# Keeping transposed rows in SBUF: stacks filled by SBUF-to-SBUF transfers instead of through DRAM, and an earlier issue of the weights' load

## The chip, the cores and the metric

One Trainium2 chip, one core. The metric is the device time of one execution in microseconds. Smaller is better. The kernel runs five engines: TensorE (PE), VectorE (DVE), ScalarE (ACT), GpSimd (POOL) and SyncE (SP), which here issues nearly all transfers.

## What is computed

The input x has 4 batches of 1024 rows of 128 channels. First comes an attention with 16 heads in which queries and keys are the same 8 channels per head of the normalised x, and the values are the whole normalised row; then a mixture of 8 experts with two chosen per row.

```python
x = L0_attn_x                                             # (4, 1024, 128)
y = layernorm(x)
q = y.reshape(b, t, 16, 8).transpose(0, 2, 1, 3)
attn = softmax(einsum('bhtk,bhsk->bhts', q, q) / sqrt(8))
o = einsum('bhts,bsc->bhtc', attn, y)                     # every head: all 128 channels
x = x + layernorm(o.transpose(0, 2, 1, 3).reshape(b, t, 16 * 128) @ weight)
x = x + layernorm(ffn(layernorm(x)))                      # layer norms, a 128x128 mix, 8 experts, top 2
```

## The kernel before

Products are made of float32 numbers split into a high and a low part, and the parts are multiplied separately. The kernel has a start, an attention stage and a tail with the experts.

**Start.** Batch by batch x is loaded, normalised by DVE and ACT into xn (the tile acc), transposed by PE, and its transpose split into xt_hi (ACT, L882) and xt_lo (DVE, L1074); the plain rows are split into xn_hi (ACT, L888) and xn_lo (POOL, `low_rows`, L504). These parts of batches 0 to 3 lie in tiles that are used otherwise later (L162 to L165): e_hi[3], the four `staged` tiles, stack_l[1], stack_r[1] and the two value tiles. PE begins the attention only when all four batches are transposed (L622 to L625).

**Attention.** A pair of heads is one unit; 16 iterations (`it`) of two pairs (`par` 0 and 1) run through 4 batches, 4 iterations each. The scores of a pair are multiplied out of two stacks of 128 partitions, stack_l and stack_r, in which the 8 channels of each head stand as interleaved or repeated high and low rows, so that a matmul over 32 partitions adds up hi*hi, hi*lo, lo*hi and lo*lo. There are two buffers of each, one per `par`. SP fills them (`load_stacks`) when PE has made the last scores of the pair that used them before (`scores_ready`). Before the change the source is xt_dram, where SP stored every transposed row in four parts (`store_transposes`); a load is six transfers. The values of a new batch are read from xn_dram (`load_values`), where `store_rows_of_x` put them.

A pair has 8 groups (`k`). For a group PE makes the scores three groups ahead (L639), ACT the exponentials (L947, into e_full) and three quarters of the high part (L953, into a ring of 4 e_hi tiles), DVE the other quarter (L1198) and the low part (L1208, into e_lo), and PE the weighted sums with the values (L677 and L684). ACT's exponential of a group waits for DVE's low part two groups before, as e_full has two buffers. PE multiplies a pair's result by the head's weights (`project`, L699) during the next pair, and DVE adds it to acc (L1100).

**Weights.** `fold_weights` (POOL) waits for w_all and w_last (which stands in ctx_t), subtracts one from the other (L513), lets DVE sum the result (L1201, at slot 2 of the first iteration; a slot is a group counted through both pairs), scales that sum (L515), subtracts it (L517) and sets a column (L520); `more_constants` then clears acc and writes the constants that DVE needs at slot 11. Before the change, SP's order ahead of the loop is: x, three small loads, the first pair's rows of batch 0 to DRAM, wait, first stack, the rest of batch 0 and all of batch 3 to DRAM, wait for them, second stack, weights, copy of the values, batches 1 and 2 to DRAM. `first_parts_stored` holds ACT and DVE before group 3, since e_hi[3] held the transposes of batch 0.

Of the kernel before, what the change touches and what calls it, by code (L numbers as in the profile page):

```python
# [4 lines left out]
F32 = mybir.dt.float32  # L5
F32R = mybir.dt.float32r
# [21 lines left out]
ROW_LAST = 7  # L28
# [18 lines left out]
NEND = len(END)  # L47
RING = 4
AHEAD = 3
PARTS = 4  # L50
NSTACK = 16 * 6
NVAL = 16 * 2
NSTORE = 16 * 6

E = 8
TOPK = 2
# [17 lines left out]
def need(eng, sem, value):  # L74

    if isinstance(value, int) and value <= 0:
        return
    eng.wait_ge(sem, value)


def build(nc, x, w_attn, attn_wt, gate_wt, gu_w, down_w, ln_cols, out):
# [4 lines left out]
    with ctx:  # L86
        def dram(name, shape):
            return nc.dram_tensor(name, shape, F32)
# [7 lines left out]
        def sem(name):  # L96
            return ctx.enter_context(nc.semaphore(name))


        xt_dram = dram("xt_dram", [NB, PPB, 2, PARTS, HS, T])  # L100
        xn_dram = dram("xn_dram", [NB, 2, P, TB * C])
        zn_dram = dram("zn_dram", [NB * T, C])

# [40 lines left out]
        asb = lambda name, shape, dt=F32: sb(name, shape, dt, attn_scope)  # L144
# [4 lines left out]
        w_all = asb("w_all", [P, H, C])  # L149
# [6 lines left out]
        ctx_t = asb("ctx_t", [P, 2, 2, HALF])  # L156


        staged = [asb(f"staged{i}", [P, 4, HALF], F32R) for i in range(4)]
        halves = lambda t: t[:].rearrange("p (a t) -> p a t", t=HALF)  # L160
        val_halves = lambda t: t[:].rearrange("p (a n) c -> p a (n c)", a=2)
        xt_hi = [e_hi[RING - 1][:, 0:2, :], staged[0][:, 0:2, :], staged[2][:, 0:2, :], halves(stack_l[1])]  # L162
        xt_lo = [e_hi[RING - 1][:, 2:4, :], staged[0][:, 2:4, :], staged[2][:, 2:4, :], halves(stack_r[1])]
        xn_hi = [val_halves(val_hi[0]), staged[1][:, 0:2, :], staged[3][:, 0:2, :], val_halves(val_hi[1])]
        xn_lo = [val_halves(val_lo[0]), staged[1][:, 2:4, :], staged[3][:, 2:4, :], val_halves(val_lo[1])]  # L165
        xn = acc
        w_last = ctx_t[:].rearrange("p a b (m n) -> p (a b m) n", n=C)
        by_rows = lambda t: t.rearrange("p a (n c) -> p (a n) c", c=C)
# [71 lines left out]
        xt_lo_ready = sem("xt_lo_ready")  # L240
        xn_hi_ready = sem("xn_hi_ready")
        xn_lo_ready = sem("xn_lo_ready")
        first_stored = sem("first_stored")
        parts_stored = [sem(f"parts_stored{b}") for b in range(NB)]
        stack_loaded = [sem(f"stack_loaded{i}") for i in range(2)]
        val_loaded = [sem(f"val_loaded{i}") for i in range(2)]
# [84 lines left out]
            for it in range(end, ITERS):  # L331
                iteration(it, it)

        def first_parts_stored(eng):

            eng.wait_ge(first_stored, 16 * PARTS)
            eng.wait_ge(parts_stored[0], 16 * PARTS)

        def item(it, low, lag):


            return it - lag if low >= lag else None
# [25 lines left out]
        def _(sp):  # L368
# [7 lines left out]
            def store_transposes(b, pairs, stored):  # L376

                sp.wait_ge(xt_hi_ready, b + 1)
                sp.wait_ge(xt_lo_ready, b + 1)
                for part, xt in enumerate((xt_hi, xt_lo, xt_lo, xt_hi)):  # L380
                    sp.dma_start(xt_dram[b, pairs, :, part].rearrange("p h k t -> (p h) k t"),  # L381
                                 xt[b][pairs.start * 2 * HS:pairs.stop * 2 * HS].bitcast(F32)).then_inc(stored, 16)

            def store_rows_of_x(b):
                sp.wait_ge(xn_hi_ready, b + 1)
                sp.wait_ge(xn_lo_ready, b + 1)
                for part, rows_part in enumerate((xn_hi, xn_lo)):
                    sp.dma_start(xn_dram[b, part], rows_part[b].bitcast(F32)).then_inc(parts_stored[b], 16)

            def load_stacks(it, par):  # L390


                parts = xt_dram[:].rearrange("b p h a k t -> (b p) h a k t")[bass.ds(it * 2 + par, 1)]
                for dup in range(2):
                    for head in range(2):
                        row = 64 * dup + 32 * head
                        hi_lo = parts[:, head, 0:2].rearrange("g a k t -> g (a k) t")
                        sp.dma_start(stack_l[par][row:row + 32, :].bitcast(F32),
                                     hi_lo.to_broadcast([2, 2 * HS, T])).then_inc(stack_loaded[par], 16)
                    sp.dma_start(stack_r[par][64 * dup:64 * dup + 64, :].bitcast(F32),  # L400
                                 parts.rearrange("g h a k t -> (g h a k) t")).then_inc(stack_loaded[par], 16)

            def load_values(b, par):
                for part, val in enumerate((val_hi, val_lo)):
                    sp.dma_start(val[par][:].rearrange("p n c -> p (n c)").bitcast(F32), xn_dram[b, part]).then_inc(val_loaded[par], 16)

            store_transposes(0, slice(0, 1), first_stored)
            sp.wait_ge(first_stored, 16 * PARTS)
            load_stacks(0, 0)
            store_transposes(0, slice(1, PPB), parts_stored[0])  # L410
            store_transposes(NB - 1, slice(0, PPB), parts_stored[NB - 1])
            store_rows_of_x(NB - 1)
            sp.wait_ge(parts_stored[0], 16 * PARTS)
            sp.wait_ge(parts_stored[NB - 1], NSTORE)
            load_stacks(0, 1)
            sp.dma_start(w_all[:], w_attn).then_inc(w_loaded, 16)
            sp.dma_start(w_last, w_attn[C - 1:C].to_broadcast([P, H, C])).then_inc(w_loaded, 16)
            sp.wait_ge(xn_hi_ready, 1)
# [3 lines left out]
            for b in range(1, NB - 1):  # L422
                store_transposes(b, slice(0, PPB), parts_stored[b])
                store_rows_of_x(b)
            for b in range(1, NB - 1):
                sp.wait_ge(parts_stored[b], NSTORE)

            def store_rows(m):

# [4 lines left out]
            def iteration(it, low, new_batch=None):  # L434
                for par in range(2):

                    need(sp, scores_ready, 16 * (it - 1) + 8 * par + 8)
                    load_stacks(it, par)
                    if new_batch:
                        need(sp, pv_done, 16 * (it - 1) + 8 * par + 8)  # L440
                        load_values(new_batch, par)
                if (m := item(it, low, ROW_LAST)) is not None:
                    store_rows(m)

            with sp.Fori(1, IPB) as it:
                iteration(it, 1)
            for b in range(1, NB):
                iteration(b * IPB, b * IPB, new_batch=b)
                if b * IPB + 1 < ROW_LAST:
                    for it in range(b * IPB + 1, b * IPB + IPB):  # L450
                        iteration(it, it)
                else:
                    with sp.Fori(b * IPB + 1, b * IPB + IPB) as it:
                        iteration(it, ROW_LAST)
            store_rows(ITERS - ROW_LAST)


# [414 lines left out]
        def _(act):  # L872
# [66 lines left out]
            def iteration(it, low):  # L939
                for par in range(2):  # L940
                    prev = (it, 0) if par else (it - 1, 1)
                    for k in range(GROUPS):
                        g = 16 * it + 8 * par + k

                        need(act, split_done, g - 1)
                        need(act, scores_ready, g + 1)
                        act.activation(e_full[:, k % 2], ps_s[:], ACT.Exp, scale=SCALE).then_inc(exp_done, 1)  # L947
                        if low == 0 and par == 0 and k == RING - 1:
                            first_parts_stored(act)

# [82 lines left out]
        def _(dve):  # L1033
# [149 lines left out]
            def iteration(it, low):  # L1183
                for slot in range(2 * GROUPS):
# [4 lines left out]
                    if low == 0 and slot == RING - 1:  # L1189
                        first_parts_stored(dve)  # L1190
                    if low == 0 and slot == GROUPS + AHEAD:

                        dve.wait_ge(const_ready, CONSTS)
# [2 lines left out]

                    need(dve, pv_done, g - RING + 1)
                    dve.tensor_copy(hi[:, ACT_UNITS:, :], full[:, ACT_UNITS:, :]).then_inc(hi_dve, 1)  # L1198
                    if low == 0 and slot == 2:
                        dve.wait_ge(w_less_last, 1)  # L1200
                        dve.tensor_reduce(w_mean[:], w_all[:], AXX, ALU.add).then_inc(w_summed, 1)  # L1201
                    if slot == 6 and (m := item(it, low, 4)) is not None:
# [219 lines left out]
```

## Time and profile before

| what | us |
|---|---|
| median of 3 runs | 1453.17 (1453.08 to 1453.54) |
| profiled execution, its own time | 1452.4 |
| span of that execution | 1450.7 |
| PE busy | 1247.0 (86%) |
| DVE busy | 1112.7 (77%) |
| ACT busy | 1104.8 (76%) |
| POOL busy | 306.6 (21%) |

The profile divides the span into 40 slices of 36 us and gives the busy tenths of each engine; a timeline gives single instructions with the idle time ahead of them and what ended it in square brackets. SPq is SP's issue of a transfer, not the transfer. The attention stage reaches from about 40 us to 1115 us, the tail from there to the end.

### The profile page before, as it was taken

Reading aid. Unit: us, or ns where it says so; the run is one execution under the profiler, and the core shown is the slowest. Engines: PE = TensorE matmul, PEld = TensorE weight load, DVE = VectorE, ACT = ScalarE, POOL = GpSimd, SP = SyncE. Lnnn points to the kernel's source line nnn. Section 1 sums busy time; section 2 is a strip of 40 time slices with the busy share of each in tenths; the row PEclk is TensorE's granted clock in tenths of the full one; section 3 lists DMA queues with packets and bytes.
Section 4 is the critical chain, followed back from the end, with each engine's and each line's share of the span. In section 5 each row is a group of like instructions: output and inputs, shape, how many; then the busy total and the mean of one; then the engine's idle time right before and its main releaser. Section 6 shows DMA issues by size and latency. Waiting matters only on the chain.

```text
span 1450.7 us, 22117 instructions
## 1 busy us (share of the span) xinstructions
PE 1247.0 (86%) x6759; PEld 954.1 (66%) x6760; DVE 1112.7 (77%) x2023; ACT 1104.8 (76%) x1004; POOL 306.6 (21%) x321
## 2 busy tenths in 40 slices
PE   2359999999999999999999999999996428999980
PEld 1237777777777777777777677777775316888870
DVE  6168888888888988888888888888888884344438
ACT  4359898999898989898888889898883325666645
POOL 5050000000101101010101101010101545666654
PEclk9879999999999999999999999999998558999995
DMA  5641110122011112211111121110102201111115
GB/s 148 216 182 36 30 29 29 38 70 66 30 30 30 30 49 64 66 36 29 33 29 33 58 70 42 34 37 30 33 5 87 109 1 37 47 45 47 45 52 159
DMA packets 41277, 81.27 MB, mean 56 GB/s; under 512 B 5040, under 2 KB 25648, under 8 KB 40720
## 3 DMA queue, kind: packets, MB, share of 16 engines
q1 hardware_dynamic: 36688, 71.38, 15.9%
q0 software_dynamic: 4544, 9.32, 2.3%
q8 instruction: 24, 0.39, 0.1%
q14 instruction: 21, 0.17, 0.0%
HBM read 59.25 MB, written 20.38 MB: 55 GB/s over the span
## 4 chain that ended last, share of the span: by engine, by line
PE 63%; DVE 14%; issue 9%; ACT 6%; DMA 3%; SPq 2%; POOL 1%; DVEq 1%; ACTq 0%
PE ps_acc L677 26%; PE ps_acc L684 12%; PE ps_s L858 7%; PE ps_s L639 5%; DVE acc L1100 5%; PE ps_acc L699 4%; PE ps_acc L846 4%; ACT e_full L947 3%; PE ps_acc L839 2%; ACT e_hi L953 2%; DMA ctx_t<-w_attn 1%; DVE e_hi L1198 1%; SPq L381 1%; DMA xn_dram<-val_lo 1%; DVE tile_hot L1328 1%
## 5 line engine op out<-in xcount | busy, mean ns | idle before, releaser
L1208 DVE TENSOR_TENSOR e_lo<-e_full,e_hi 128x2048 fp32r<-128x2048 f32 x256 | 586.9, 2293 | 100.7 <-ACT e_hi L953 95.1
L947 ACT ACTIVATE e_full<-ps_s 128x2048 f32<-128x2048 f32 x256 | 481.3, 1880 | 138.0 <-PE ps_s L639 99.8
L677 PE MATMUL ps_acc<-e_hi,val_hi 128*128 128x512 f32 x1024 | 432.0, 422 | 24.0 <-DVE acc L1100 23.9
L677 PE MATMUL ps_acc<-e_hi,val_lo 128*128 128x512 f32 x1024 | 405.5, 396 | 0.0
L953 ACT ACTIVATE e_hi<-e_full 128x1536 fp32r<-128x1536 f32 x256 | 380.9, 1488 | 10.1
L684 PE MATMUL ps_acc<-e_lo,val_hi 128*128 128x512 f32 x1024 | 279.2, 394 | 0.0
L677 PEld LDWEIGHTS ps_acc<-e_hi,val_hi 128*128 128x128 f32 x1024 | 193.3, 189 | 117.3 <-issue 46.5
L684 PEld LDWEIGHTS ps_acc<-e_lo,val_hi 128*128 128x128 f32 x1024 | 193.0, 188 | 45.6
L677 PEld LDWEIGHTS ps_acc<-e_hi,val_lo 128*128 128x128 f32 x1024 | 194.0, 189 | 34.6
L639 PE MATMUL ps_s<-stack_r,stack_l 32*128 32x512 f32 x1024 | 131.3, 501 | 48.7 <-ACT e_full L947 39.2
L1100 DVE SCALAR_TENSOR_TENSOR acc<-ps_acc,z_inv,acc 128x128 f32 (+1 forms) x496 | 139.7, 345 | 11.9 <-DVE z_inv L1093 8.3
L1198 DVE CAST e_hi<-e_full 128x512 fp32r<-128x512 f32 x256 | 112.3, 439 | 29.2 <-ACT e_full L947 15.7
L639 PEld LDWEIGHTS ps_s<-stack_r,stack_l 32*128 32x128 f32 x1024 | 49.6, 183 | 127.4 <-issue 73.4
L558 POOL TENSOR_TENSOR var_res<-mv_res,eps_rows 128x2 f32<-128x2 f32 x24 | 6.0, 250 | 565.6 <-DVE mv_res L1115 565.6
L699 PEld LDWEIGHTS ps_acc<-w_all,ctx_t 128*128 128x128 f32 x992 | 120.3, 191 | 5.2
L699 PE MATMUL ps_acc<-w_all,ctx_t 128*128 (+1 forms) x992 | 120.7, 275 | 0.0
L1370 DVE TENSOR_TENSOR rows_lo<-zn,rows_hi 128x128 fp32r<-128x128 f32 x71 | 20.8, 292 | 115.7 <-ACT rows_hi L1009 115.7
L1009 ACT ACTIVATE zn<-ps_acc,ln_sb 128x128 f32<-128x128 f32 x71 | 32.5, 457 | 80.1 <-PE ps_acc L866 80.1
L599 POOL DMA_INDIRECT back_dram<-zn,row_of x71 | 69.9, 985 | 48.2 <-DVE zn L1375 44.0
L846 PE MATMUL ps_acc<-down_sb,gu_raw 128*128 x568 | 75.1, 275 | 0.0
L595 POOL DMA_INDIRECT zn<-zn_dram,token_of x71 | 68.8, 970 | 27.8 <-PE ps_acc L866 20.4
L909 ACT ACTIVATE ctx_t<-ps_acc 128x1024 f32<-128x1024 f32 x64 | 64.4, 1007 | 10.5 <-PE ps_acc L684 10.5
(194 smaller groups left out, 1188.2 us busy)
## 6 DMA issues: line engine op xcount, KB each, us to landing
stack_l<-xt_dram SPq DMA_DIRECT2D x128, 128.0 KB
stack_r<-xt_dram SPq DMA_DIRECT2D x64, 256.0 KB
xt_dram<-staged SPq DMA_DIRECT2D x8, 512.0 KB, 9.4
gu_raw<-gu_w SPq DMA_DIRECT2D x1, 4096.0 KB, 13.0
val_hi<-xn_dram SPq DMA_DIRECT2D x6, 512.0 KB, 3.5
val_lo<-xn_dram SPq DMA_DIRECT2D x6, 512.0 KB, 4.6
x_sb<-x SPq DMA_DIRECT2D x4, 512.0 KB, 5.8
xn_dram<-staged SPq DMA_DIRECT2D x4, 512.0 KB, 13.7
```

What stands on the lines that cost most here:

```text
L599: pool.indirect_dma_start(back_dram[:], bass.IndirectOffsetOnAxis(row_of[:, n:n + 1], 0), y_sb[n % UNROLL], None).then_inc(y_stored[n % UN ...
L639: last = pe.matmul(ps_s[:, u, :], stack_l[par][32 * u:32 * u + 32, s * P:(s + 1) * P], stack_r[par][32 * u:32 * u + 32, half * HALF:(half ...
L677: pe.matmul(ps_acc[half][:, head, :], v[par][:, s, :], e_hi[k % RING][:, u, :], start=(i == 0 and head not in begun), stop=False)
L684: last = pe.matmul(ps_acc[half][:, head, :], val_hi[par][:, s, :], e_lo[k % RING][:, u, :], start=False, stop=(i == 3 and u >= 2))
L699: last = pe.matmul(ps_acc[1][:, head, n * P:(n + 1) * P], ctx_t[:, head, half, n * P:(n + 1) * P], head_weights(it, par, head), start=True ...
L846: last = pe.matmul(ps_y[s % 2], inner_t[s % 2][:, n * P:(n + 1) * P], down_sb[:, bass.ds(down_e, 1), n, :].rearrange("p a c -> p (a c)"), ...
L858: last = pe.matmul(ps_gu[s % 2][:, part, :], row[s], w[:, bass.ds(gu_e, 1), cols].rearrange("p a f -> p (a f)"), start=(n == 0), stop=(n = ...
L947: act.activation(e_full[:, k % 2], ps_s[:], ACT.Exp, scale=SCALE).then_inc(exp_done, 1)
L953: act.activation(e_hi[k % RING][:, 0:ACT_UNITS, :], e_full[:, k % 2, 0:ACT_UNITS, :], ACT.Copy).then_inc(hi_act, 1)
L1100: ins = dve.scalar_tensor_tensor(rows_sum, ps[:, head, n * P:(n + 1) * P], z_inv[:, head, half * 4 + n:half * 4 + n + 1], rows_sum, ALU.mu ...
L1198: dve.tensor_copy(hi[:, ACT_UNITS:, :], full[:, ACT_UNITS:, :]).then_inc(hi_dve, 1)
L1208: dve.tensor_tensor(lo[:], full, hi[:], ALU.subtract).then_inc(split_done, 1)
```

## The change

Transposed rows get tiles of their own in SBUF, `xt[b][part]`, eight tiles of 128 x 1024, in the room of the four `staged` tiles; xt_dram and `store_transposes` go. A stack is filled by 16 transfers out of these tiles, each of 16 neighbouring partitions into every fourth partition of one half of a stack. The weights' two loads are issued right behind the loads of x. The plain rows of batches 1 and 2 now wait for their store in e_hi[2] and e_hi[3], and those of batch 3 in the second value tiles as before; `staging_free` makes ACT and DVE wait for these stores before groups 2 and 3. The sum over the weights moves from slot 2 to slot 4 of DVE. SP's loop over the iterations is written out. The main parts of the diff:

```diff
-PARTS = 4
-NSTACK = 16 * 6
+DUPS, QUADS = 2, 4
+L_PARTS, R_PARTS = (0, 1, 0, 1), (0, 0, 1, 1)
+NSTACK = 16 * DUPS * 2 * QUADS
...
-        staged = [asb(f"staged{i}", [P, 4, HALF], F32R) for i in range(4)]
+        xt = [[asb(f"xt{b}_{part}", [P, T], F32R) for part in range(2)] for b in range(NB)]
...
+        xt_hi, xt_lo = ([halves(xt[b][part]) for b in range(NB)] for part in range(2))
+        xn_hi = [val_halves(val_hi[0]), e_hi[RING - 2][:, 0:2, :], e_hi[RING - 1][:, 0:2, :], val_halves(val_hi[1])]
...
+        def staging_free(eng, k):
+
+            if k in (RING - 2, RING - 1):
+                eng.wait_ge(parts_stored[k - RING + 3], NVAL)
...
+            sp.dma_start(w_all[:], w_attn).then_inc(w_loaded, 16)
+            sp.dma_start(w_last, w_attn[C - 1:C].to_broadcast([P, H, C])).then_inc(w_loaded, 16)
...
-                parts = xt_dram[:].rearrange("b p h a k t -> (b p) h a k t")[bass.ds(it * 2 + par, 1)]
-                for dup in range(2):
-                    for head in range(2):
-                        row = 64 * dup + 32 * head
-                        hi_lo = parts[:, head, 0:2].rearrange("g a k t -> g (a k) t")
-                        sp.dma_start(stack_l[par][row:row + 32, :].bitcast(F32),
-                                     hi_lo.to_broadcast([2, 2 * HS, T])).then_inc(stack_loaded[par], 16)
-                    sp.dma_start(stack_r[par][64 * dup:64 * dup + 64, :].bitcast(F32),
-                                 parts.rearrange("g h a k t -> (g h a k) t")).then_inc(stack_loaded[par], 16)
+                b, first = it // IPB, (it % IPB * 2 + par) * 2 * HS
+                for dup in range(DUPS):
+                    for stack, parts in ((stack_l, L_PARTS), (stack_r, R_PARTS)):
+                        for q, part in enumerate(parts):
+                            sp.dma_start(stack[par][64 * dup + q:64 * dup + 64:QUADS, :].bitcast(F32),
+                                         xt[b][part][first:first + 2 * HS, :].bitcast(F32)).then_inc(stack_loaded[par], 16)
...
-            store_transposes(0, slice(0, 1), first_stored)
-            sp.wait_ge(first_stored, 16 * PARTS)
+            sp.wait_ge(xt_hi_ready, 1)
+            sp.wait_ge(xt_lo_ready, 1)
             load_stacks(0, 0)
-            store_transposes(0, slice(1, PPB), parts_stored[0])
-            store_transposes(NB - 1, slice(0, PPB), parts_stored[NB - 1])
-            store_rows_of_x(NB - 1)
-            sp.wait_ge(parts_stored[0], 16 * PARTS)
-            sp.wait_ge(parts_stored[NB - 1], NSTORE)
             load_stacks(0, 1)
-            sp.dma_start(w_all[:], w_attn).then_inc(w_loaded, 16)
-            sp.dma_start(w_last, w_attn[C - 1:C].to_broadcast([P, H, C])).then_inc(w_loaded, 16)
-            sp.wait_ge(xn_hi_ready, 1)
+            for b in (1, 2, 3):
+                store_rows_of_x(b)
+            sp.wait_ge(parts_stored[NB - 1], NVAL)
             sp.wait_ge(xn_lo_ready, 1)
...
-                        if low == 0 and par == 0 and k == RING - 1:
-                            first_parts_stored(act)
+                        if low == 0 and par == 0:
+                            staging_free(act, k)
...
-                    if low == 0 and slot == 2:
+                    if low == 0 and slot == 4:
                         dve.wait_ge(w_less_last, 1)
                         dve.tensor_reduce(w_mean[:], w_all[:], AXX, ALU.add).then_inc(w_summed, 1)
```

## Rows read from the trace of the kernel before

**Rows 1.** The page, busy tenths of TensorE in 40 slices of the span.

```profile
PE   2359999999999999999999999999996428999980
```

**Rows 2.** Stretches: us, busy of PE, PEld, DVE, ACT, POOL, granted clock, DMA share, GB/s.

```profile
10.00:12.00 2.00, 0.88 (x5) 0.91 (x5) 1.97 (x11) 1.91 (x4) 1.33 (x1) 1.00 0.01 4
...
36.00:38.00 2.00, 0.00 (x0) 0.00 (x0) 0.00 (x0) 0.00 (x0) 0.00 (x0) 1.00 0.99 340
...
90.00:92.00 2.00, 2.00 (x6) 1.52 (x6) 2.00 (x1) 2.00 (x2) 2.00 (x1) 0.50 0.13 53
...
200.00:300.00 100.00, 99.17 (x512) 72.76 (x511) 82.94 (x106) 91.56 (x60) 0.00 (x0) 1.00 0.11 35
```

**Rows 3.** Waits of the span: us in total, times, longest us.

```profile
ACT e_full L947 <- DVE e_lo L1208: 36.0, 2, 33.9
```

**Rows 4.** The chain that ended last, 0 to 140 us: start us, us, what.

```profile
40.86 12.05 DMA xn_dram<-val_lo
...
57.75 20.04 DMA ctx_t<-w_attn
...
77.86 4.50 POOL w_all L513
```

**Rows 5.** Timeline of 0 to 40 us: start us, us, engine, line, operation [idle before].

```profile
15.46 2.85 SPq L381 DMA_DIRECT2D xt_dram<-e_hi  x4
...
23.96 0.55 SPq L400 DMA_DIRECT2D stack_r<-xt_dram  x1
...
28.34 2.33 POOL L504 TENSOR_TENSOR val_lo<-acc,val_hi 128x1016 fp32r<-128x1016 f32 x1 [1.76 <-ACT val_hi L888]
...
30.29 1.23 DVE L1074 TENSOR_TENSOR stack_r<-ps_acc,stack_l 128x1024 fp32r<-128x1024 f32 x1 [1.98 <-ACT stack_l L882]
...
38.76 0.80 PE L639 MATMUL ps_s<-stack_r,stack_l 32*128 32x512 f32 x4 [9.56 <-DMA stack_r<-xt_dram]
38.91 1.90 SPq L388 DMA_DIRECT2D xn_dram<-val_hi  x1
39.66 1.88 ACT L947 ACTIVATE e_full<-ps_s 128x2048 f32<-128x2048 f32 x1 [9.41 <-PE ps_s L639]
```

**Rows 6.** Timeline of 40 to 100 us, all engines.

```profile
48.13 1.48 ACT L953 ACTIVATE e_hi<-e_full 128x1536 fp32r<-128x1536 f32 x1
...
48.89 0.80 PE L677 MATMUL ps_acc<-e_hi,val_hi 128*128 128x512 f32 x1
...
54.30 0.61 PE L639 MATMUL ps_s<-stack_r,stack_l 32*128 32x512 f32 x4
...
82.39 2.29 DVE L1201 TENSOR_REDUCE w_mean<-w_all 128x16 f32<-128x2048 f32 x1 [33.32 <-POOL w_all L513]
...
87.34 5.66 POOL L517 TENSOR_TENSOR w_all<-w_all,w_mean 128x2048 f32<-128x2048 f32 x1
...
88.83 0.80 PE L639 MATMUL ps_s<-stack_r,stack_l 32*128 32x512 f32 x4 [30.95 <-ACT e_full L947]
89.45 3.84 DVE L1198 CAST e_hi<-e_full 128x512 fp32r<-128x512 f32 x1
```

**Rows 7.** Timeline of TensorE alone: scores 6 to 9 of the first pair.

```profile
93.71 0.50 PE L639 MATMUL ps_s<-stack_r,stack_l 32*128 32x512 f32 x4
...
97.58 0.51 PE L639 MATMUL ps_s<-stack_r,stack_l 32*128 32x512 f32 x4 [0.40 <-ACT e_full L947]
...
101.88 0.51 PE L639 MATMUL ps_s<-stack_r,stack_l 32*128 32x512 f32 x4 [0.82 <-ACT e_full L947]
...
105.30 0.51 PE L639 MATMUL ps_s<-stack_r,stack_l 32*128 32x512 f32 x4
```

**Rows 8.** Timeline of SP: the loads of two stacks and one of values.

```profile
98.30 1.68 SPq L398 DMA_DIRECT2D stack_l<-xt_dram  x2
...
130.11 1.49 SPq L398 DMA_DIRECT2D stack_l<-xt_dram  x2
...
299.53 0.33 SPq L405 DMA_DIRECT2D val_hi<-xn_dram  x1
```

**Rows 9.** The page, DMA issues: count, KB each, median us to landing.

```profile
out<-x_sb SPq DMA_DIRECT2D x4, 256.0 KB, 2.4
```

More of the change, by code:

```diff
@@ L49 @@
 AHEAD = 3
-PARTS = 4
-NSTACK = 16 * 6
+DUPS, QUADS = 2, 4
+L_PARTS, R_PARTS = (0, 1, 0, 1), (0, 0, 1, 1)
+NSTACK = 16 * DUPS * 2 * QUADS
 NVAL = 16 * 2
-NSTORE = 16 * 6
 E = 8
@@ L97, in sem @@
             return ctx.enter_context(nc.semaphore(name))
-        xt_dram = dram("xt_dram", [NB, PPB, 2, PARTS, HS, T])
         xn_dram = dram("xn_dram", [NB, 2, P, TB * C])
@@ L156, in build @@
         ctx_t = asb("ctx_t", [P, 2, 2, HALF])
-        staged = [asb(f"staged{i}", [P, 4, HALF], F32R) for i in range(4)]
+        xt = [[asb(f"xt{b}_{part}", [P, T], F32R) for part in range(2)] for b in range(NB)]
         halves = lambda t: t[:].rearrange("p (a t) -> p a t", t=HALF)
         val_halves = lambda t: t[:].rearrange("p (a n) c -> p a (n c)", a=2)
[L162 to L165, printed above, removed]
+        xt_hi, xt_lo = ([halves(xt[b][part]) for b in range(NB)] for part in range(2))
+        xn_hi = [val_halves(val_hi[0]), e_hi[RING - 2][:, 0:2, :], e_hi[RING - 1][:, 0:2, :], val_halves(val_hi[1])]
+        xn_lo = [val_halves(val_lo[0]), e_hi[RING - 2][:, 2:4, :], e_hi[RING - 1][:, 2:4, :], val_halves(val_lo[1])]
         xn = acc
@@ L242, in build @@
         xn_lo_ready = sem("xn_lo_ready")
-        first_stored = sem("first_stored")
         parts_stored = [sem(f"parts_stored{b}") for b in range(NB)]
@@ L332, in each_iteration @@
                 iteration(it, it)
-        def first_parts_stored(eng):
-            eng.wait_ge(first_stored, 16 * PARTS)
-            eng.wait_ge(parts_stored[0], 16 * PARTS)
+        def staging_free(eng, k):
+            if k in (RING - 2, RING - 1):
+                eng.wait_ge(parts_stored[k - RING + 3], NVAL)
         def item(it, low, lag):
@@ L374, in _ @@
             sp.dma_start(gate_wt_sb[:], gate_wt).then_inc(small_loaded, 16)
[L376 to L382, printed above, removed]
+            sp.dma_start(w_all[:], w_attn).then_inc(w_loaded, 16)
+            sp.dma_start(w_last, w_attn[C - 1:C].to_broadcast([P, H, C])).then_inc(w_loaded, 16)
             def store_rows_of_x(b):
@@ L421, in _ @@
                 sp.dma_start(val[1][:].bitcast(F32), val[0][:].bitcast(F32)).then_inc(val_loaded[1], 16)
[L422 to L426, printed above, removed]
             def store_rows(m):
@@ L432, in store_rows, with iteration @@
                              gate_zn[:]).then_inc(zn_stored, 16)
-            def iteration(it, low, new_batch=None):
+            def iteration(it, new_batch):
                 for par in range(2):
+                    if new_batch and par == 0:
+                        sp.wait_ge(xt_hi_ready, new_batch + 1)
+                        sp.wait_ge(xt_lo_ready, new_batch + 1)
                     need(sp, scores_ready, 16 * (it - 1) + 8 * par + 8)
@@ L439, in iteration @@
                     if new_batch:
+                        if par == 0:
+                            sp.wait_ge(parts_stored[new_batch], NVAL)
                         need(sp, pv_done, 16 * (it - 1) + 8 * par + 8)
                         load_values(new_batch, par)
-                if (m := item(it, low, ROW_LAST)) is not None:
+                if (m := item(it, it, ROW_LAST)) is not None:
                     store_rows(m)
[L445 to L454, printed above, removed]
+            for it in range(1, ITERS):
+                iteration(it, new_batch=it // IPB if it % IPB == 0 else None)
             store_rows(ITERS - ROW_LAST)
@@ L1188, in iteration @@
                     full, hi, lo = e_full[:, k % 2], e_hi[k % RING], e_lo[k % RING]
-                    if low == 0 and slot == RING - 1:
-                        first_parts_stored(dve)
+                    if low == 0:
+                        staging_free(dve, slot)
                     if low == 0 and slot == GROUPS + AHEAD:
```

## Prediction

> **What bounds the kernel now.** Read the busy slices of the page first [rows 1]. From the fourth slice to the thirtieth TensorE stands at 9 of 10; only the first three slices and the tail are thin. The stretch from 200 to 300 us says it in numbers: TensorE busy 99.17 us of 100, ScalarE 91.56, VectorE 82.94 [rows 2]. There a transfer off the path buys nothing. So a change of transfers can pay in the first 100 us alone, or do harm in the middle.
>
> Next comes the longest single wait on the engines that feed TensorE [rows 3]. ScalarE waits once 33.9 us for VectorE's low part. VectorE in turn stood before its sum over the weights (82.39 [rows 6]), which waits for POOL's first subtraction on them, at 77.86 [rows 4]. The chain of waits says what POOL was waiting for: the second half of the weights' load, issued at 57.75 and landed 20.04 us later; SP could not issue it sooner since it stood 12.05 us on the stores of the last batch [rows 4]. So one chain holds everything: store x transposed, read it back, store the other batches, then load the weights, subtract (4.50 us [rows 4]), sum, go on. The other loss is in the timeline of the start: the last transposed half of x is ready at 30.29 + 1.23 = 31.52, but the first scores begin at 38.76, after 9.56 us of waiting for a stack [rows 5]. In the timeline of 40 to 100 us TensorE then stops before scores 5 (I count the groups of a pair from 0) for 30.95 us, until 88.83 [rows 6].
>
> **The change part by part.** All times below are on the profiled execution: span 1450.7, own time 1452.4, 0.77 under the median of 1453.17. I subtract the sum from the median, as nothing in the sum depends on those 0.77 us.
>
> *Start.* The two trips through DRAM ahead of the first stack go. SP can begin the stack as soon as batch 0 is transposed, at 15.46 where it issues a store today [rows 5]. A stack is now 16 transfers of 64 KB instead of 6. No row shows such a transfer's issue; the nearest are 0.33 us (a 512 KB load of values), 0.55 (a 256 KB stack_r load) and 2.85 / 4 = 0.71 (a 64 KB store of the same rows) [rows 5, 8]. I take 0.55, a transfer into the same stacks, and keep 0.33 to 0.71. Then 15.46 + 16 x 0.55 = 24.3 for the issue, and 2.4 us for landing [rows 9]: 26.7, at most 29.2. TensorE waits for all four batches' transposes anyway, until 31.52. So this wait falls away whole, with 2.3 us of cover at the worst end, and what is late next is the transpose chain. First scores at about 31.6: **7.15 us gained**.
>
> *Weights' load beside x.* Two more DMAs of 1 MB each, behind the four of x and the small ones on SP, issued by about 8.3. The x transfers are over by 10 us: the DMA share is 0.01 from 10 to 12 [rows 2]. At 300 GB/s (the stores of today reach 340 in the stretch from 36 to 38 [rows 2]) 2 MB take 7 us, so they land about 17 to 20; were the second as slow as today (20.04), 28. POOL gets to the subtraction after its last low part, 28.34 + 2.33 = 30.7 [rows 5], and ends it at 35.2. VectorE asks for it in group 4, near 50. The cover is 14 us; the cost is nothing. Ahead of the first stack in the queues, the weights can push it to 20 + 9 = 29, still before 31.5. The wait of 30.95 us on TensorE goes: **30.95 us gained**.
>
> *Clock.* After that stop the first matmuls ran at the low level: granted clock 0.50 (1.2 GHz) in the stretch from 90 to 92 [rows 2]. From scores 5 to scores 6 TensorE took 93.71 - 88.83 = 4.88 us; at the high level such a step takes 105.30 - 101.88 = 3.42 [rows 6, 7]. Without the stop: **1.46 us gained**. The first weighted group stays slow: 48.89 to 54.30 is 5.4 us [rows 6], where a step at the high level less its scores takes 3.42 - 0.5 = 2.9. The four scores ahead of the stop lasted 0.80 us as those under the granted 0.50 did, against 0.51 later [rows 5 to 7], so I read this stretch as the low level too. If it rose, 2.5 us more would be won: kept for the low end.
>
> *The sum over the weights moves to group 4.* VectorE's 2.29 us [rows 6] and POOL's steps behind it (the subtraction of the mean, 5.66 us with its waiting, and the clearing of acc) still run beside the groups, and a cast of VectorE that fell into the 5.66 took 3.84 us [rows 6]. Today this leaves TensorE idle 0.40 and 0.82 us before scores 7 and 8 [rows 7]. Shifted, with group 4 near 47.8, I get the sum at 50.1 to 52.4, the low part at 54.7, POOL's subtraction next to groups 5 and 6, and 1.7 to 2.7 us of idle before scores 8 to 10. The change against today's 1.22 is -0.5 to -1.5: **1.0 us lost**, bounds +1.2 (it hides) and -3.8 (a second cast is held up as long).
>
> *New waits.* Batches 1 and 2 of the plain rows now wait in e_hi 2 and 3, and ScalarE and VectorE wait for their stores before groups 2 and 3. Behind ScalarE's wait stands the next exponential, for which TensorE waits. SP has 32 stack transfers to issue before these stores: 15.46 + 32 x 0.55 = 33.1. Each batch is 1 MB, 3.3 us at a little under the 340 GB/s that stores reached [rows 2], plus 2.4 to land: batch 1 at about 39, batch 2 at 42.5. With 0.71 us: 44 and 47.5. The need: high part of group 2 at 48.13 - 7.15 = 41.0. It may be later, since its 1.48 us and the exponential's 1.88 would end at 44.3, and TensorE takes scores 4 only at 54.30 - 7.15 = 47.15 [rows 5, 6]: 2.8 us of slack, so 43.8 for batch 1 and by the same count 47.3 for batch 2. Nothing is lost at 0.55; 0.2 us at 0.71. The copy of the values waits for batch 3 (about 46) and is needed near 72, at the second pair. **0**, with the rest as a rival.
>
> *Middle.* A pair takes 130.11 - 98.30 = 31.8 us [rows 8]. SP issues 16 transfers in 9 us of it, in code that is written out instead of looped. Half the pair and more is cover, and TensorE stays the bound: **0**, from -0 to the rival below. The tail is not touched.
>
> Sum: 7.15 + 30.95 + 1.46 - 1.0 = 38.6 us. 1453.2 - 38.6 = 1414.6. Own range: 1410 (idle hidden, first weighted sums fast) to 1418 (-3.8 and the slow issue).
>
> **The rivals.** *A, the stores take the weights' place.* The 32 small transfers hold SP or the queues, so batches 1 and 2 land late. For it: SP's issue has stretched to 1.90 us when the queues were full [rows 5]. Against it: the stores of transposes are gone from these 80 us, 8 MB by the code. If a 64 KB transfer takes 1.0 us, SP reaches the stores at 47.5 and batch 2 lands at 47.5 + 2 x 3.3 + 2.4 = 56.5, 9.2 us past its time: 1424; at 1.4 us 1437.
>
> *B, two engines.* While the last of the stack_l transfers drain, the DMA share stands at 0.13 with 53 GB/s, two of 16 engines [rows 2]. If the new transfers also go over two, a stack takes 1.05 MB / 53 GB/s = 19.8 us: hidden in a pair of 31.8, but the two first stacks end at 55, and batch 2 lands at 55 + 6.6 + 2.4 = 64, 17 us late: 1431.5.
> The Trainium skill (DMA: Bandwidth & Descriptors, section "Why a DMA increments its semaphore by 16 and not by 1") says that a transfer uses the largest number of engines up to 16 that divides the slowest dimension of both sides; that is 2 for the old stack_l loads, as the share of 0.13 agrees, and 16 for 16 rows on both sides, and by that rule B doesn't occur.
>
> *C, slower than before.* The 16 transfers pass one at a time. From 31.8 / 16 = 1.99 us each, a stack no longer fits in its pair, and every excess counts 31 times. One engine at 53 / 2 = 26.5 GB/s needs 2.47 us: 39.6 per stack, 7.8 x 31 = 242 us, and at the start batch 2 lands at 15.5 + 79 + 9 = 103.5, 56 late: about 1710. Against it: today's transfers are issued two in 1.49 us [rows 8], without waiting for a landing of 2.4.
> The same page (Anatomy of one DMA) puts about 2 us of fixed cost on a transfer, and its rules want small ones merged; one at a time that would be an estimated 2.15 us each, 16 x 2.15 = 34.4 per stack, past the point by 2.6 us, with the start about 1540.
>
> *D, the weights are no earlier in effect*, for example since the load waits for x's queues: POOL would have to get them after 45, where today's slowest landing gives 28. Each us beyond costs one.
>
> **How the numbers follow.** Forecast 0.74 (1410 to 1418); A 0.15; B 0.06; C 0.03; D 0.02, half of it with no gain. The likeliest is 1414.6. The range reaches into A as far as 1428, which leaves out the rest of A, B, C and D, under 0.2. About 0.2% can be told from no change here: faster 0.96, within 0.01, slower 0.03.
>
> **What would show it.** After: first scores at 31.6; no wait over 3 us on TensorE before 100 us; POOL's first subtraction at 30.7 with no wait for a DMA; scores 8 near 62 (101.88 before); the DMA share over 0.13 while stacks load; TensorE still over 99 us in a stretch of 100 in the middle. Wrong would be: ScalarE waiting for the stores of x's rows before groups 2 or 3 (A), a stack that arrives after 31.6 (B), or TensorE waiting for stacks in the middle (C).

## The result, and the profile after

The changed kernel takes 1412.44 us (median of 4 runs, 1411.98 to 1413.36) where the kernel before took 1453.34 beside it (4 runs, 1453.08 to 1453.54): ratio 0.972, 95% interval 0.971 to 0.973. The forecast was 1414.6, from 1410 to 1418. The profiled execution has an own time of 1411.98 us and a span of 1410.1, 40.6 less than the span before (1450.7).

The page after: its first line, the busy tenths of TensorE and of the DMA engines in 40 slices, and what crossed to HBM.

```profile
span 1410.1 us, 22214 instructions
...
PE   2899999999999999999999999999994329999970
...
DMA  7511112332111222222212322111204001111125
...
HBM read 25.70 MB, written 11.99 MB: 27 GB/s over the span
```

Against [rows 1] the second and third slices have gone from 3 and 5 to 8 and 9. The middle was full before and is full now, which the two stretches of 100 us show (the columns are those of [rows 2]); the stretch from 18 to 20 is one in which stacks are loaded, that from 38 to 40 one in which x's rows are stored:

```profile
18.00:20.00 2.00, 0.54 (x3) 0.57 (x4) 0.66 (x3) 2.00 (x5) 1.97 (x2) 1.00 0.68 107
38.00:40.00 2.00, 0.51 (x4) 0.00 (x2) 1.35 (x3) 2.00 (x2) 0.00 (x0) 1.00 1.02 412
100.00:200.00 100.00, 99.80 (x515) 73.87 (x516) 83.19 (x106) 91.41 (x60) 0.00 (x0) 1.00 0.20 33
200.00:300.00 100.00, 99.76 (x519) 73.64 (x518) 83.34 (x114) 90.70 (x58) 0.00 (x0) 1.00 0.26 53
```

The timeline of the first 72 us after, all engines (start, us, engine, line, operation, idle before). L389 is the load of a stack, L380 the store of x's rows, L489 POOL's first subtraction on the weights, L615 the scores:

```profile
7.33 0.43 SPq L373 DMA_DIRECT2D w_all<-w_attn  x1
7.80 0.43 SPq L374 DMA_DIRECT2D ctx_t<-w_attn  x1
...
15.45 2.48 SPq L389 DMA_DIRECT2D stack_l<-xt  x4
...
21.92 5.22 DVE L1031 TENSOR_SCALAR acc<-x_sb,mv,rstd 128x128 f32<-128x128 f32 x4
...
30.60 4.52 POOL L489 TENSOR_TENSOR w_all<-w_all,ctx_t 128x2048 f32<-128x2048 f32 x1
...
31.59 0.80 PE L615 MATMUL ps_s<-stack_r,stack_l 32*128 32x512 f32 x4 [2.42 <-issue]
...
35.78 3.22 SPq L380 DMA_DIRECT2D xn_dram<-e_hi  x4
...
40.99 0.80 PE L615 MATMUL ps_s<-stack_r,stack_l 32*128 32x512 f32 x4 [2.48 <-ACT e_full L923]
41.03 1.48 ACT L929 ACTIVATE e_hi<-e_full 128x1536 fp32r<-128x1536 f32 x1
...
46.14 0.51 PE L615 MATMUL ps_s<-stack_r,stack_l 32*128 32x512 f32 x4
...
49.01 2.28 DVE L1177 TENSOR_REDUCE w_mean<-w_all 128x16 f32<-128x2048 f32 x1
49.56 0.51 PE L615 MATMUL ps_s<-stack_r,stack_l 32*128 32x512 f32 x4
...
52.97 0.51 PE L615 MATMUL ps_s<-stack_r,stack_l 32*128 32x512 f32 x4
...
53.86 2.29 DVE L1184 TENSOR_TENSOR e_lo<-e_full,e_hi 128x2048 fp32r<-128x2048 f32 x1
53.96 5.67 POOL L493 TENSOR_TENSOR w_all<-w_all,w_mean 128x2048 f32<-128x2048 f32 x1
...
56.07 3.84 DVE L1174 CAST e_hi<-e_full 128x512 fp32r<-128x512 f32 x1
...
59.82 0.51 PE L615 MATMUL ps_s<-stack_r,stack_l 32*128 32x512 f32 x4
...
64.20 0.50 PE L615 MATMUL ps_s<-stack_r,stack_l 32*128 32x512 f32 x4 [0.91 <-ACT e_full L923]
...
68.00 0.51 PE L615 MATMUL ps_s<-stack_r,stack_l 32*128 32x512 f32 x4 [0.32 <-ACT e_full L923]
...
71.42 0.51 PE L615 MATMUL ps_s<-stack_r,stack_l 32*128 32x512 f32 x4
```

The reader is to see three things. The scores 0 no longer wait for a stack. ScalarE's high part of group 2 (41.03) has no wait in front of it, so the stores from 35.78 on are not felt. And the stop of 30.95 us before scores 5 [rows 6] is gone: scores 4 and 5 begin at 46.14 and 49.56.

Where the time went is read from the starts of the same scores in the two traces. Of the kernel before, scores 11 stands here, the timeline of TensorE; the others are in [rows 5 to 7].

```profile
112.16 0.51 PE L639 MATMUL ps_s<-stack_r,stack_l 32*128 32x512 f32 x4
```

| Scores | before | after | earlier by | gained since the line above |
| --- | --- | --- | --- | --- |
| 0 | 38.76 | 31.59 | 7.17 | 7.17: the start |
| 4 | 54.30 | 46.14 | 8.16 | 0.99: the first weighted group |
| 5 | 88.83 | 49.56 | 39.27 | 31.11: the stop |
| 6 | 93.71 | 52.97 | 40.74 | 1.47: the clock after the stop |
| 8 | 101.88 | 59.82 | 42.06 | 1.32: the waits before 7 and 8 fall away |
| 9 | 105.30 | 64.20 | 41.10 | -0.96: a wait before 9 |
| 11 | 112.16 | 71.42 | 40.74 | -0.36: a wait before 10 |

At scores 11 the change has its 40.74 us, and the span is 40.6 shorter: all is won in the first 72 us, and on balance nothing is won or lost after.

### The profile page after: what moved, and what is told of

Its sections match the earlier page's. It is cut to its first block, busy times and chain, and to the rows that moved or that the text cites. A ratio compares the mean times of both kernels' runs of the same rounds, so it can differ in the third digit from the quotient of the medians.

```text
span 1410.1 us, 22214 instructions
## 1 busy us (share of the span) xinstructions
PE 1245.3 (88%) x6759; PEld 953.6 (68%) x6760; DVE 1112.8 (79%) x2023; ACT 1105.1 (78%) x1004; POOL 306.7 (22%) x321
## 4 chain that ended last, share of the span: by engine, by line
PE 65%; DVE 15%; issue 10%; ACT 7%; POOL 1%; DVEq 1%; DMA 0%; SPq 0%; ACTq 0%
PE ps_acc L653 26%; PE ps_acc L660 12%; PE ps_s L834 7%; PE ps_s L615 5%; DVE acc L1076 5%; PE ps_acc L822 4%; PE ps_acc L675 4%; ACT e_full L923 4%; ACT e_hi L929 2%; PE ps_acc L815 2%; DVE e_hi L1174 1%; DVE acc L1031 1%; DVE tile_hot L1304 1%; DVE stats L1021 1%; DVE z_t L1302 1%
## 5 line engine op out<-in xcount | busy, mean ns | idle before, releaser
L615 PE MATMUL ps_s<-stack_r,stack_l 32*128 32x512 f32 x1024 | 130.9, 499 | 10.6 <-ACT e_full L923 8.2
L615 PEld LDWEIGHTS ps_s<-stack_r,stack_l 32*128 32x128 f32 x1024 | 49.4, 183 | 88.9 <-issue 66.2
```

The source lines that it names most:

```text
L615: last = pe.matmul(ps_s[:, u, :], stack_l[par][32 * u:32 * u + 32, s * P:(s + 1) * P], stack_r[par][32 * u:32 * u + 32, half * HALF:(half ...
```

## Experiments

Beside the two kernels, eleven runs. Their times stand against runs of the kernel before on the same chip (medians 1453.57 to 1453.9). The changed kernel itself ran twice more as the partner of the others: 1413.1 and 1412.45.

### The weights alone

The kernel before with nothing but the weights' load moved:

```diff
             sp.dma_start(gate_wt_sb[:], gate_wt).then_inc(small_loaded, 16)
+            sp.dma_start(w_all[:], w_attn).then_inc(w_loaded, 16)
+            sp.dma_start(w_last, w_attn[C - 1:C].to_broadcast([P, H, C])).then_inc(w_loaded, 16)
...
-            sp.dma_start(w_all[:], w_attn).then_inc(w_loaded, 16)
-            sp.dma_start(w_last, w_attn[C - 1:C].to_broadcast([P, H, C])).then_inc(w_loaded, 16)
```

> The kernel before with one part of the change: the weights' two loads right behind the loads of x; all trips through DRAM stay. Theory: the 30.95 us stop before scores 5 and its clock cost of 1.46 go, the first scores stay at 38.8; the second stack, issued at 53, must land before scores 8 near 68, which leaves 0 to 2 us of loss: 1421 (1419 to 1425). Rival (the early load needs the stacks from SBUF, because the stores and the two-engine loads then hold the second stack or batch 0's last rows): less than 20 us gained, 1433 or more.

Measured: 1426.33 us (1425.47 to 1427.52), ratio 0.981 (0.979 to 0.983), 5 us more than expected and just above the expected 1419 to 1425, with a span of 1424.7. Scores 11 began at 80.03, 32.1 earlier than before: the expected gain was there. It was then partly given back. TensorE's timeline of this kernel, and then SP's:

```profile
69.79 0.51 PE L639 MATMUL ps_s<-stack_r,stack_l 32*128 32x512 f32 x4 [1.44 <-DMA stack_r<-xt_dram]
...
104.90 0.51 PE L639 MATMUL ps_s<-stack_r,stack_l 32*128 32x512 f32 x4 [4.12 <-DMA stack_r<-xt_dram]
109.88 0.51 PE L639 MATMUL ps_s<-stack_r,stack_l 32*128 32x512 f32 x4
```

```profile
52.92 1.45 SPq L400 DMA_DIRECT2D stack_l<-xt_dram  x2
...
73.30 3.30 SPq L390 DMA_DIRECT2D xn_dram<-staged  x2
88.09 1.67 SPq L400 DMA_DIRECT2D stack_l<-xt_dram  x2
```

Two waits for a stack appear that the stop of 31 us had covered: scores 8 wait for the load begun at 52.92, scores 16 for that of 88.09. Each load takes 16.8 to 16.9 us from its first issue until TensorE goes on (69.79 - 52.92, 104.90 - 88.09). The second could have been issued behind scores 7, which began at 64.85, as it is in the kernel before (98.30, with scores 7 at 97.58 [rows 7, 8]). But SP was still storing the other batches, until 76.6, and in its program it then waits for these stores to land. After that wait a group takes 4.98 us (109.88 - 104.90) instead of 3.42, so that some 5.7 us of the 32.1 are lost there; the span has kept 26.0. So the early load needs no stacks from SBUF to gain most of its 32 us, but a second wait stood behind the first.

### The transfers, with the weights late

Two kernels undo the other half: the changed kernel with the weights' two DMAs behind the first two stacks (ahead of the stores of x's rows), or behind the copies of the values (after those stores). Neither is exactly the old place: in the kernel before, the weights stood behind the second stack and ahead of the copies. The expectation for the second kernel says otherwise and is wrong in that. The edit of the first:

```diff
-            sp.dma_start(w_all[:], w_attn).then_inc(w_loaded, 16)
-            sp.dma_start(w_last, w_attn[C - 1:C].to_broadcast([P, H, C])).then_inc(w_loaded, 16)
...
             load_stacks(0, 1)
+            sp.dma_start(w_all[:], w_attn).then_inc(w_loaded, 16)
+            sp.dma_start(w_last, w_attn[C - 1:C].to_broadcast([P, H, C])).then_inc(w_loaded, 16)
             for b in (1, 2, 3):
                 store_rows_of_x(b)
```

> The changed kernel with the weights' loads moved behind the 32 stack transfers, ahead of the stores of x's rows. Theory (the early place has 14 us of cover, so it is not needed): weights land near 43, POOL subtracts until 48, VectorE asks at 49; the stores of batches 1 and 2 land 5 us later than before, some 2 us past their slack: 0 to 3 us over the changed kernel, 1414.5. Rival (the early place is what wins): 8 us or more lost, 1420 and up, with VectorE waiting for POOL's first subtraction.

> The changed kernel with the weights' loads behind the copy of the values, the place they had before relative to it. Theory: issue near 46.9, landed near 53.5, POOL's subtraction until 58, VectorE asks at 49 and stands 9 us, of which TensorE feels 7 to 8: 1420. Rival (POOL has cover there too): within 1 us of the changed kernel, 1412.

Measured: 1419.65 us behind the stacks (1417.69 to 1423.75; ratio 0.976, 0.974 to 0.977), 7.2 slower than the change; 1423.02 behind the copies (1422.45 to 1423.54; ratio 0.979, 0.977 to 0.980), 10.6 slower.

Behind the stacks, the timeline, of the slowest of the four executions (1423.75):

```profile
45.02 4.53 POOL L489 TENSOR_TENSOR w_all<-w_all,ctx_t 128x2048 f32<-128x2048 f32 x1 [14.38 <-DMA ctx_t<-w_attn]
...
47.49 1.48 ACT L929 ACTIVATE e_hi<-e_full 128x1536 fp32r<-128x1536 f32 x1 [6.56 <-DMA xn_dram<-e_hi]
...
50.79 0.80 PE L615 MATMUL ps_s<-stack_r,stack_l 32*128 32x512 f32 x4 [3.99 <-ACT e_full L923]
...
73.86 0.80 PE L615 MATMUL ps_s<-stack_r,stack_l 32*128 32x512 f32 x4 [2.54 <-ACT e_full L923]
```

POOL was done at 49.55, before VectorE asked for its result, as expected. What was late were the stores of x's rows: they had 2 MB of weights ahead of them in the queues, and landed in a median of 10.3 us instead of 4.6. So ScalarE waited 6.56 us before group 2. The expectation had put these stores 5 us later and 2 us past their slack, for a loss of 0 to 3 us: the right mechanism, too small. The time came near the rival's (1420 and up), but not by the rival's wait, since VectorE did not stand for POOL. In this trace scores 4 began 4.65 us later than in the changed kernel, and the step to scores 5 (56.74) took 5.95 us instead of 3.42, with a granted clock of 0.50 (1.2 GHz) from 50 to 56 us. These two make 7.2. A second stop of 2.54 us, before scores 9, came with the rest of the 11.8 us that the span of this execution is longer; whether the other three had it no trace shows.

Behind the copies the stores are free again (4.6 us to landing), and the old chain is back, shorter:

```profile
60.08 2.29 DVE L1177 TENSOR_REDUCE w_mean<-w_all 128x16 f32<-128x2048 f32 x1 [11.29 <-POOL w_all L489]
...
66.53 0.80 PE L615 MATMUL ps_s<-stack_r,stack_l 32*128 32x512 f32 x4 [10.35 <-ACT e_full L923]
```

The time is 3 us over the expected 1420; VectorE stood 11.29 us where 9 were expected. The transfers with the weights in this late place are thus worth about 31 us (1453.9 - 1423.0), the weights alone about 28 (1453.9 - 1426.3), both together 41: they overlap, since each shortens the same stop, which is 30.95 us in the kernel before, 10.35 with the transfers alone, and gone with the weights early.

### How near rival A is

The second stack is loaded twice at the start, the second time behind the landing of the first, so that SP comes to the stores of x's rows at 48.01 instead of 35.78:

```diff
             load_stacks(0, 0)
+            load_and_wait(0, 1)
             load_stacks(0, 1)
```

with `load_and_wait`: the same 16 transfers with their own semaphore (a counter that an engine can wait for), and a wait of SP for it.

> The changed kernel with the second stack loaded twice in the start, the second load issued when the first has landed: 16 more transfers and a landing, so that the stores of x's rows start some 12.6 us later. Theory of the slack: batch 1 lands near 53.5 instead of 41 and is needed by about 43 to 44, so ScalarE waits before group 2 and TensorE loses 9.5 us (7.5 to 12): 1422. Rival (the new waits have far more cover than I counted): within 2 us of the changed kernel.

Measured: 1426.94 us (1423.27 to 1428.3), ratio 0.982 (0.980 to 0.983). That is 14.5 us over the change, where 7.5 to 12 were expected. The profiled execution, the fastest of the four (1423.27), has a span of 1421.4, 11.3 more than the change. The timeline:

```profile
48.01 3.15 SPq L381 DMA_DIRECT2D xn_dram<-e_hi  x4
...
52.69 1.48 ACT L939 ACTIVATE e_hi<-e_full 128x1536 fp32r<-128x1536 f32 x1 [11.82 <-DMA xn_dram<-e_hi]
...
56.00 0.80 PE L625 MATMUL ps_s<-stack_r,stack_l 32*128 32x512 f32 x4 [9.36 <-ACT e_full L933]
```

The stores came 12.2 us later and ScalarE waited 11.82, so ScalarE had about 0.4 us of slack. TensorE's scores 4 began 9.86 us later (56.00 for 46.14), so TensorE had about 2.4. The step to scores 5 (60.98) then took 4.98 us instead of 3.42, which makes 11.4 in all. Rival A's mechanism is real; the changed kernel escapes it by little. Why the other three executions (1425.71 to 1428.3) took longer stays open.

### The sum over the weights

The sum at group 2 instead of group 4, in the changed kernel:

```diff
-                    if low == 0 and slot == 4:
+                    if low == 0 and slot == 2:
```

> The changed kernel with VectorE's sum over the weights back at slot 2. Theory: the first weighted group at the low clock holds TensorE until 46, so a sum of 2.3 us at 42 is covered, and POOL's steps come two groups earlier; the 1.2 us of idle before scores 9 and 10 may go: 0 to 1.2 us faster than the changed kernel, 1411.5. Rival (the move to group 4 was needed): the sum delays the low part of group 2 and with it the exponential of group 4: 2 to 3 us slower, 1415.

Measured: 1411.92 us (1411.67 to 1412.62), ratio 0.971 (0.970 to 0.973), beside 1413.1 (1411.9 to 1413.39) for the changed kernel. The ranges overlap: no difference that these runs can tell. The idle time (0.79 us twice, before scores 7 and 8) stays, whichever group has the sum.

### Loads twice, three times

Every stack after the first two is loaded two or three times, SP waiting for each landing but the last:

```diff
+                    load_and_wait(it, par)
                     load_stacks(it, par)
```

> The changed kernel with every stack after the first two loaded twice, the second time when the first has landed: 2 x 10.1 + 2 x 2.5 = 25.2 us of a pair's 31.4. Theory (the middle is bound by TensorE, and the point is 1.99 us for a transfer): no change, 1412.4 within 1. Rival (transfers slow the engines, or the load is nearer to its deadline than counted): 5 us or more slower.

> As loads_twice with three loads: 3 x 10.1 + 3 x 2.5 = 37.8 us for each stack after the first two, over a pair's 31.4. Theory (the point is where the transfers of a stack no longer fit in a pair): 6.4 us on each of 30 stacks, less a few of slack ahead: 1412 + 185 = 1597 (1575 to 1615), TensorE waiting for stacks once in every pair. Rival (something else than the pair's length sets the cover, for example transfers overlap the next pair's): under 1500.

Measured: twice 1412.18 us (1411.58 to 1412.47), ratio 0.971 (0.970 to 0.973); three times 1507.07 (1506.8 and 1507.35), ratio 1.037 (1.035 to 1.039). The stretch of 200 to 300 us with the loads twice:

```profile
200.00:300.00 100.00, 99.85 (x519) 73.73 (x519) 83.56 (x114) 90.78 (x58) 0.00 (x0) 1.00 0.47 81
```

The same stretch with the loads three times:

```profile
200.00:300.00 100.00, 96.22 (x477) 71.06 (x474) 75.24 (x100) 83.45 (x53) 0.00 (x0) 0.95 0.58 91
```

With the loads three times, one line of the waits of the span (us in total, times, longest us):

```profile
PE ps_s L626 <- DMA stack_r<-xt: 66.5, 29, 4.7
```

And SP's timeline there, the first issue of the first of three loads, for three stacks:

```profile
81.80 2.39 SPq L392 DMA_DIRECT2D stack_l<-xt  x4
...
117.26 2.39 SPq L392 DMA_DIRECT2D stack_l<-xt  x4
...
152.12 2.40 SPq L392 DMA_DIRECT2D stack_l<-xt  x4
```

With twice the loads TensorE stays at 99.85 of 100: the middle is covered, as expected. With three times TensorE waits 29 times for a stack, as rival C would have it. The size was overrated by a factor of two (185 us expected): the expectation let SP wait for all three landings, but nothing waits for the third, and took 31.4 us for a pair. Per stack SP needs 35.2 us (from 81.80 to 152.12, two stacks), and a pair takes 32.1 (from 89.22 to 988.25 in the changed kernel, 28 pairs): 3.1 x 30 = 93 us, where 94.6 were measured (1507.07 - 1412.45).

### Less of POOL in the start

A try at a faster kernel. In the changed kernel VectorE's last normalisation of x runs beside POOL's low parts of x and takes 5.22 us (at 21.92 in the timeline above) where the others took 1.1. POOL's low parts of batches 1 to 3 are put behind it; in a second version all low parts come ahead of the subtraction on the weights, which waits for the low part of group 1.

```diff
-            for b in range(NB):
-                low_rows(b)
+            low_rows(0)
+            pool.wait_ge(xn_ready, NB)
+            low_rows(1)
+            low_rows(2)
+            less_last()
+            low_rows(3)
```

and in the second version `low_rows(3)`, `pool.wait_ge(split_done, 2)`, `less_last()` as the last three lines. In both, the stores of batches 1 and 2 go ahead of the second stack.

> The changed kernel with POOL's low parts of batches 1 to 3 held back until VectorE has normalised the last batch, POOL's first subtraction ahead of batch 3's low part, and the stores of batches 1 and 2 ahead of the second stack. Theory: VectorE's normalising of the last batch took 5.2 us instead of 1.1 beside POOL's low parts; the transposes, which now set the first scores, come 3.5 us earlier (28.1), with 0 to 1.4 lost to POOL beside the first casts: 2 to 3.5 us faster than the changed kernel, 1409.5. Rival (the start is not bound by the transposes but by the first stack or the stores): within 1 us of it, 1412.4.

> As less_pool_in_start, but POOL makes all low parts before the first cast (23.2 to 30.1) and its first subtraction only after VectorE's second low part, in the time in which TensorE makes its first weighted group at the low clock. Theory: in less_pool_in_start the low part of group 0 took 4.18 us instead of 2.29 beside POOL's last low part, and scores 3 came 1.1 us late by it; here scores 3 start at 37.8, and the subtraction is covered: 3 to 3.5 us faster than the changed kernel, 1409.3. Rival (POOL's lost time only moves, and the subtraction holds the cast of group 2 past its slack): 0 to 2 us faster, 1411.

Measured: 1410.86 us (1409.96 to 1411.67), ratio 0.971 (0.969 to 0.972), beside 1413.1 of the changed kernel; the second 1410.98 (1410.07 to 1411.47), ratio 0.970 (0.969 to 0.972), beside 1412.45. The timeline of the first version:

```profile
22.00 1.10 DVE L1038 TENSOR_SCALAR acc<-x_sb,mv,rstd 128x128 f32<-128x128 f32 x4
...
28.34 0.80 PE L622 MATMUL ps_s<-stack_r,stack_l 32*128 32x512 f32 x4 [2.49 <-DMA stack_r<-xt]
...
32.26 2.52 POOL L481 TENSOR_TENSOR val_lo<-acc,val_hi 128x1016 fp32r<-128x1016 f32 x1
32.75 4.18 DVE L1191 TENSOR_TENSOR e_lo<-e_full,e_hi 128x2048 fp32r<-128x2048 f32 x1 [0.16 <-ACT e_hi L936]
```

The timeline of the second version:

```profile
38.79 4.71 POOL L490 TENSOR_TENSOR w_all<-w_all,ctx_t 128x2048 f32<-128x2048 f32 x1 [8.64 <-DVE e_lo L1192]
39.76 5.88 DVE L1192 TENSOR_TENSOR e_lo<-e_full,e_hi 128x2048 fp32r<-128x2048 f32 x1 [0.71 <-ACT e_hi L937]
```

The normalisation is back at 1.10 us and scores 0 begin 3.25 us earlier. But POOL's work has to go somewhere, and where it goes VectorE's low part grows from 2.29 to 4.18 or 5.88 us. The stack, too, has become late: scores 0 now wait for it, so that moving the transposes further ahead would gain nothing there. Some 2.2 us are left of 3 in the first version, within its expected 2 to 3.5, and 1.5 in the second, as its rival had it (0 to 2); the intervals of the ratios overlap those of the change, so this is at the edge of what can be told.

## Why the prediction held, and where it missed

*Bound and Start.* Held. 7.17 us for 7.15: the first scores came at 31.59, when the transposes were done, and the stack was there. An issue took 0.62 us (2.48 for four) where 0.55 was taken. By that the stack's 16 issues end at about 25.5, and with 2.4 us to land it is there at 28: 3.5 us of cover were left, inside the two ends of the text. The run with less of POOL in the start bears this out: with the transposes earlier, scores 0 waited for the stack until 28.34.

*Weights' load beside x.* Held in size: 31.11 for 30.95. POOL began at 30.60 behind its last low part and waited for no DMA. But 14 us of cover on POOL alone do not make a place free. The kernel with the weights behind the stacks shows that POOL's cover is not what limits the place: 2 MB in front of the stores of x's rows cost 7 us while POOL was still in time. Early is right here for the reason that the step gives last: nothing behind the weights in the queues is late by them. They are issued by 8.23 us and land by 16.2, and the first stack is issued only at 15.45.

*Clock.* The step after the stop held, 1.47 for 1.46. The first weighted group was taken to stay as it was and gained 0.99: it went to the short matmuls at its last high part instead of behind its low parts. This is not steady. From scores 3 to scores 4 it took 5.15 us here, 5.85 and 5.42 in the two repeats, 6.14 before, so that the gain of 0.99 is in part luck of this execution (0.29 and 0.72 there); what sets the moment was not tried. The prediction read the slow stretch as the low level from durations. The rows don't bear that out: the granted clock is 1.00 (2.4 GHz) from 48 to 54 us before, and 1.00 from 41 to 46 after.

*The sum over the weights.* This is the step that failed: 1.0 us lost was forecast, and on balance nothing was lost (1.32 - 0.96 - 0.36 = 0.00 in the table). Before scores 9 and 10 TensorE waited 0.91 + 0.32 = 1.23 us, as it had waited 1.22 before scores 7 and 8 [rows 7]. The two casts that POOL holds up are shifted by two groups (3.84 us at 89.45 [rows 6] and at 56.07), no more of them are hit. The forecast had laid the steps on a grid of groups; the same pattern moved as a whole was the simpler reading. The run with the sum at group 2 shows no difference from its place that could be told.

*New waits.* The sign held, with a smaller reserve than the text had. The stores were issued from 35.78 instead of 33.1, at 0.63 us per transfer rather than 0.55, and yet no wait appeared before groups 2 and 3; the run with the stores 12.2 us later shows a wait of 11.82 there. The forecast's 2.8 us of slack on TensorE was nearly right (2.4 in that run). So this change stood within 2.4 us of rival A.

*Middle.* Held: 99.76 us busy in 100, with twice the loads 99.85. The point of rival C, about 2.0 us per transfer, is bracketed, not located: at twice the loads nothing is lost (SP is busy with a stack for 23 us, from 89.10 to 112.15, of the 32.1), at 35.2 us per stack against 32.1 the excess counts about 30 times.

*Rival B.* The DMA share was 0.68 while stacks load, where two engines gave 0.13 [rows 2]. That row, 90 to 92 us, was misread: no stack load was under way there, as the second stack was issued from 52.97 and the next from 98.30 [rows 8]. The number holds all the same: from 110 to 112 us, with only that next load under way, the share is 0.13 at 51 GB/s. The Trainium skill's rule (DMA: Bandwidth & Descriptors, section "Why a DMA increments its semaphore by 16 and not by 1") on the number of engines agrees with both shares: 0.13 is two of 16, and 0.68 needs at least 11.

*Rival C.* The fixed cost of about 2 us that the Trainium skill fits for a transfer issued by GpSimd (DMA: Bandwidth & Descriptors, section "Anatomy of one DMA — SWDGE (gpsimd) path") would bind if the transfers, which SP issues here, passed one at a time. Here four were issued in 2.48 us, each landing after a median of 2.4 or 2.5, so they overlap.

*The sum.* 7.17 + 0.99 + 31.11 + 1.47 + 0 = 40.74 for 38.6 forecast: the 2.1 us are the two small terms, about 1.0 each. The large terms held by their mechanism; the two small ones were both put too low. One entry of the list of signs was worded too broadly: "no wait over 3 us on TensorE before 100 us" holds from the first scores on; ahead of them TensorE still waits for the transposes' inputs, 11.1 and 5.8 us at the longest.

## What to carry to other kernels

Price a removed wait by the next one in its shadow: the weights' load alone gave 28 us where the stop was 31, and nothing waited for the late stack in the profile of before, since the stop had moved the need for it. For a DMA that is moved, look at what is queued behind it before looking at who needs it: 2 MB ahead of four stores of 512 KB cost 7 us, while the engine that reads the 2 MB had time. And for work repeated per pair, the first question is whether it fits into the period of the pair; below that point doubling it was free, and above it every excess counted some 30 times.

## What the runs showed of the hardware

- A transfer of 64 KB from 16 neighbouring partitions into 16 rows of a stack was issued every 0.62 us, at 107 GB/s and a DMA share of 0.68; the 512 KB stores reached 412 GB/s at 1.02 [the stretches above]. Whether issue or data sets this pace was not separated: 64 KB in 0.63 us is 104 GB/s. Within the first stack the time from issue to landing rises from 2.3 to 2.7 us, so the data lag behind the issue a little. The Trainium skill (SBUF — State Buffer, section "Door 1: The DMA port swizzle (why `[64,N]` ≈ `[32,N]`)") lets 16 neighbouring partitions reach 4 of 16 ports of 27.2 GB/s; that gives an estimated 109 GB/s, which would agree, but the issue gives nearly the same number.
- VectorE pays for POOL's place, and which of the two starts first matters. Where it started behind a POOL instruction that was still running, the low part (two inputs from SBUF) took 4.18 and 5.88 us instead of 2.29, and both times it ended 2.1 us behind POOL's instruction (36.93 for 34.78, 45.64 for 43.50), as if it had stood until then. In the changed kernel the cast at 56.07 took 3.84 us instead of 0.42 and ended 0.3 us behind POOL's (59.91 for 59.63), while the low part at 53.86, which started 0.1 us ahead of the same POOL instruction, kept its 2.29. The four instructions of a normalisation took 5.22 instead of 1.1 beside POOL's low parts. The Trainium skill's rule on who shares a port (SBUF — State Buffer, section "Who interferes with whom") names two inputs from SBUF as such a case, and the low part's numbers agree.
- TensorE's pace after a stop: after stops of 2.0 to 2.5 us the scores lasted 0.80 us, against 0.51 behind a busy stretch. The granted clock doesn't always tell the two apart. It was 0.50 (1.2 GHz) from 74 to 78 us in the run with the weights behind the stacks, where the scores at 73.86 lasted 0.80. It was 1.00 (2.4 GHz) from 41 to 46 us in the changed kernel, where the scores at 40.99 lasted 0.80 too and the matmuls of the weighted sums 0.63 and, from 44.88 on, 0.41. Why these were slow under a granted 1.00 stays open.
